# Cross-attention with top-16 selection: candidates of two row tiles compared in one VectorE instruction, counts summed a quarter tile later

## What was changed

The comparison of a row tile with its sixteenth score (a tensor_scalar on 129 candidates) is made once for two row tiles, after the second, as a tensor_tensor on 258 candidates with the two sixteenth scores broadcast. The result tile loses its division in thirds. The sum of the counted row and the check of it each come one quarter tile later in VectorE's order.

```diff
-                reach = [sbuf(s, f"reach{r}", [P, NT, 3, THIRD + 1], BF16) for r in range(2)]
+                reach = [sbuf(s, f"reach{r}", [P, NT, NCAND + 1], BF16) for r in range(2)]
...
                             dve.wait_ge(s_top, at(FT * n + 3))
                             dve.sem_inc(s_held, 1)
-                            nc.vector.tensor_scalar(reach[r][:, w, :, 0:THIRD],
-                                                    cand[:, w, :].rearrange("p (a b) -> p a b", a=3),
-                                                    b[:, 7:8], None, ALU.is_ge).then_inc(s_cmp, 1)
+                            if w % 2 == 1:
+                                two = slice(w - 1, w + 1)
+                                nc.vector.tensor_tensor(reach[r][:, two, 0:NCAND], cand[:, two, :],
+                                                        next8[r][:, two, 7:8].to_broadcast([P, 2, NCAND]),
+                                                        ALU.is_ge).then_inc(s_cmp, 2)
...
-                                if w == 2 and part == 2:
+                                if w == 2 and part == 3:
                                     check(u, k)
...
-                                if w == 2 and part == 0:
+                                if w == 2 and part == 1:
                                     count(u, k)
...
-                            nc.tensor.matmul(psC, onesb[:, :], reach[r][:, w, :, 0:THIRD], start=(w == 0), stop=(w == NT - 1),
+                            nc.tensor.matmul(psC, onesb[:, :], reach[r][:, w, 0:NCAND], start=(w == 0), stop=(w == NT - 1),
```

More of the change, by code:

```diff
@@ L986, in cross_attention @@
             NCAND = NCH * 8 + 1
-            THIRD = NCAND // 3
             RUN = -(-LC // NCH)
```

## The program it belongs to

```python
scores = jnp.einsum('bqhd,bkhd->bhqk', q, k) / jnp.sqrt(jnp.float32(D))
top_s, top_i = jax.lax.top_k(scores, TOPK)          # TOPK = 16 of 1601
attn = jax.nn.softmax(top_s, axis=-1)
vg = jnp.take_along_axis(v_bh[:, :, None, :, :], top_i[..., None], axis=3)
o = jnp.einsum('bhqk,bhqkd->bqhd', attn, vg).reshape(B, L, C)
```

## Where the time went without the edit

| | us |
|---|---|
| median of 3 runs (lowest, highest) | 1584.13 (1579.43, 1588.28) |
| profiled execution, its own time | 1582.86 |
| profiled execution, span | 1581.0 |
| TensorE (PE) busy | 1329.7 |
| VectorE (DVE) busy | 1220.7 |
| ScalarE (ACT) busy | 1018.7 |
| GpSimd (POOL) busy | 1042.0 |

### Its profile

How to read it: one execution, slowest core, us unless ns; L and a number is a source line. 1 busy time by engine, 2 the same in 40 slices (tenths; PEclk the granted TensorE clock), 3 DMA queues, 4 the chain that set the end, 5 groups by cost and what they waited for, 6 DMA issues and landing times. The chain is left out here.

```text
span 1581.0 us, 34467 instructions
## 1 busy us (share of the span) xinstructions
PE 1329.7 (84%) x10454; PEld 732.0 (46%) x10454; DVE 1220.7 (77%) x6059; ACT 1018.7 (64%) x1489; POOL 1042.0 (66%) x996
## 2 busy tenths in 40 slices
PE   5899947765688888888888888888888888689998
PEld 2666636542244444444444444444444444346665
DVE  1677746555899999999999999999999999433232
ACT  1233414411599998999999989999999999311111
POOL 0233434513689898889899889898899898651310
PEclk9999969977599999999999999999999999889999
DMA  6477699523212212222223322222222221122000
GB/s 188 144 238 242 213 253 250 153 73 106 81 43 59 57 47 58 58 47 61 58 48 90 89 49 62 56 50 59 52 52 62 57 48 46 52 106 80 14 14 14
DMA packets 228976, 139.47 MB, mean 88 GB/s; under 512 B 146711, under 2 KB 200093, under 8 KB 228253
## 3 DMA queue, kind: packets, MB, share of 16 engines
q1 hardware_dynamic: 228766, 137.07, 31.8%
HBM read 79.22 MB, written 57.81 MB: 87 GB/s over the span
## 5 line engine op out<-in xcount | busy, mean ns | idle before, releaser
L1166 DVE MAX8 cand<-S 128x8 f32<-128x101 f32 (+1 forms) x4096 | 761.0, 248 | 13.0 <-DVEq L1226 8.7
L1294 ACT ACTIVATE W<-psB 128x512 f32<-128x512 f32 (+1 forms) x832 | 467.7, 638 | 72.1 <-PE psB L1368 70.6
L1121 POOL TENSOR_SCALAR N<-S,next 128x1601 bf16<-128x1601 f32 x256 | 411.9, 1609 | 41.9 <-DVE next L1187 19.1
L1125 POOL TENSOR_SCALAR N<-N 128x1601 bf16<-128x1601 bf16 x256 | 390.9, 1527 | 49.5 <-POOL N L1121 37.5
L1276 ACT COPY S<-psS 128x1601 f32<-128x1601 f32 x256 | 389.7, 1522 | 36.4 <-PE psS L1343 25.5
L1365 PE MATMUL psB<-QX,KX 99*128 99x512 bf16 (+1 forms) x832 | 320.3, 385 | 31.9 <-POOL N L1125 24.8
L1368 PE MATMUL psB<-negbig,N 128*128 128x128 bf16 (+1 forms) x3328 | 323.2, 219 | 0.0
L1343 PE MATMUL psS<-KX,QX 96*128 96x512 bf16 (+1 forms) x1024 | 223.5, 342 | 107.6 <-ACT S L1276 96.4
L1368 PEld LDWEIGHTS psB<-negbig,N 128*128 128x128 bf16 (+1 forms) x3328 | 259.7, 99 | 99.7 <-issue 1.4
L1381 PE MATMUL psO<-W,VX 128*32 128x512 f32 x1536 | 205.3, 607 | 0.7 <-ACT W L1294 0.7
L1343 PEld LDWEIGHTS psS<-KX,QX 96*128 96x128 bf16 x1024 | 85.0, 99 | 198.2 <-ACT S L1276 119.3
(11 more groups left out here) (130 smaller groups left out, 1660.6 us busy)
## 6 DMA issues: line engine op xcount, KB each, us to landing
oc_d<-OL SPq DMA_DIRECT2D x64, 256.0 KB, 6.3
KX<-kc_d SPq DMA_DIRECT2D x64, 150.1 KB
kc_d<-spare SPq DMA_DIRECT2D x72, 128.0 KB, 2.0
vc_d<-vhc SPq DMA_DIRECT2D x4, 1664.0 KB, 6.9
VX<-vc_d SPq DMA_DIRECT2D x64, 104.0 KB
KX<-kc_d SPq DMA_DIRECT2D x64, 100.1 KB
cs<-in_ctx_dram SPq DMA_DIRECT2D x4, 1536.0 KB
K<-ks_d SPq DMA_DIRECT2D x16, 384.0 KB, 5.8
```

Source lines behind the costliest of these rows:

```text
L1121: nc.gpsimd.tensor_scalar(N[r][w][:, 0:LC], S[r][w][:, 0:LC], -1.0, next8[r][:, w, 7:8], ALU.mult, ALU.add).then_inc(s_half, 1)
L1125: nc.gpsimd.tensor_scalar(N[r][w][:, 0:LC], N[r][w][:, 0:LC], FAR, 0.0, ALU.min, ALU.max).then_inc(s_pick, 1)
L1166: run = nc.vector.max(cand[:, w, 8 * c:8 * c + 8], S[r][w][:, c * RUN:min(LC, (c + 1) * RUN)])
L1294: nc.scalar.activation(W[0:rows[kt], slot(k, kt), :], psB[bank(k, j)][0:rows[kt], :], ACT.Exp).then_inc(s_e, 1)
```

## On the chip

Run time went up by 0.52%.

The kernel after the change takes 1589.68 us (median of 15 runs, 1586.17 to 1594.95) against 1580.16 us (median of 15 runs of the kernel before, 1578.14 to 1588.28). The ratio is 1.0052, with a 95% interval of 1.0040 to 1.0063: slower, by about 8 us (the two medians lie 9.5 us apart).

A forecast was written before the change was run, and what follows sets the result against it. The prediction took GpSimd to bound the cross-attention, 945 us for 64 heads; VectorE's saving of 20 us lay off the path, so at most 1.9 us could come back. It expected 1583 us, range 1574 to 1594.

The forecast's parts named there:

- the likeliest case: Whole kernel: the time stays the same, chance 0.7, against 0.1 for faster and 0.2 for slower.
- GpSimd sets the pace: Cross-attention: GpSimd takes 14.76 us a head, 945 us for 64 heads; of VectorE's saving at most 1.9 us comes back.
- The pair holds VectorE 0.34 us instead of 0.50: Comparisons in the cross-attention: 0.16 us saved a pair, 0.3 us a head, 20 us over the stage.
- VectorE has about 0.34 us a head to spare: Cross-attention, 440 to 1340 us: VectorE's 20.7 us of waits for the counts, over some 61 heads, are its spare time.
- The check ends in time for TensorE: Cross-attention: the later check ends near 912.8 us instead of 911.9, before the head's last mark at 913.1, which TensorE also needs.
- The strongest way to the other side: Comparisons beside busy GpSimd: 0.82 us each, GpSimd held up 0.2 us by each of 128, 1609 us; slower had chance 0.2.

## Afterwards

### Why the prediction was wrong

The kernel became 0.52% slower (1.0040 to 1.0063), where no difference was forecast, at 1583 us within 1574 to 1594 us. The measured 1589.68 us lies in that range, but the likeliest case was the wrong one.

**Main cause: the comparison now reads two tensors from SBUF, and such a VectorE instruction here waits until the GpSimd instruction in progress has ended.** 120 of the 128 paired comparisons were held up, and each of these ended 0.26 to 0.29 us after GpSimd's instruction, whatever its own start; undisturbed, one takes 0.41 us, on average they took 0.73. With the pair and the later order kept, but the comparison done with one tensor from SBUF and a scalar operand, it took 0.47 us each time and the kernel 1581.21 us, ratio 1.0000 (0.9984 to 1.0016) to the kernel before (1581.04 us on that chip). With the two-operand form for each tile, so four a head instead of two, the kernel took 1617.45 us in one run.

The Trainium skill, page "SBUF — State Buffer", section "SBUF: two separate sides", says that VectorE and GpSimd share a pair of SBUF ports as an exclusive lock and not as a split of bandwidth, and that a VectorE instruction with two SBUF inputs takes part in it when the GpSimd instruction reads SBUF. The trace agrees: the ends 0.26 to 0.29 us behind GpSimd's are a wait for the whole instruction and no sharing.

Point by point:

- *GpSimd sets the pace, at 14.76 us a head, and what VectorE saves is worth next to nothing.* Right. With the pair as a one-tensor instruction VectorE's pair fell from 0.49 to 0.38 us, and the time stayed (1.0000). With the later sum alone VectorE's waits for counts fell from 20.7 to 8.5 us, and the time stayed (0.9988, 0.9972 to 1.0003).
- *The pair holds VectorE 0.34 us instead of 0.50.* This step failed, and it is the main one. It took the median of a 256-element instruction with two SBUF tensors, 425 ns, for the cost here. For an undisturbed one that is about right (0.41 us), but 46 of the 48 instructions behind that median met no GpSimd instruction, and this comparison runs where GpSimd runs nearly without a pause. It held VectorE 0.65 us on average: 0.16 us more a pair instead of 0.16 less, so 0.3 us more a head. The warning stood in the trace of the kernel before, in the longest of the 48: the two that began while GpSimd worked took 1147 ns, and both ended 0.28 us after GpSimd's instruction. One of them (start us, us, engine, line, operation):

```profile
351.33 1.16 POOL L401 TENSOR_TENSOR spare<-R,spare 128x512 bf16<-128x512 f32 x1 [1.08 <-DVE spare L395]
351.62 1.15 DVE L452 TENSOR_TENSOR xs<-xs,tmp 128x256 f32<-128x256 f32 x1
```

- *VectorE has about 0.34 us a head to spare, measured by its waits for the counts.* There was spare time, and it is one reason why the loss is small, but not all of the 0.3 us came from it: between 440 and 1340 us the pairs held VectorE 18.7 us longer, and its idle time fell by 10.3 us, from 30.0 to 19.75; the rest went into a longer stage. The waits for the counts are a poor measure of it, as the later sum alone cuts them from 20.7 to 8.5 us. The spare time also lets VectorE recover when something delays it. In the kernel before, the sum of the counts came about 2.0 us after GpSimd began to split the maxima, and went back to that within a head or two of each disturbance (the inversion of a batch's sums on VectorE). In the kernel after, the first such inversion raised this distance from 1.9 to 3.4 us, and it stayed there for nine heads; in the tenth it was 4.9 us, and GpSimd lost 3 us. Why VectorE no longer caught up isn't shown.
- *The check ends in time for TensorE.* This failed, not through the quarter tile, since with the later order alone TensorE has no wait for the check. With VectorE behind, TensorE waited 11.5 us for it between 440 and 1340 us, 21 times. Twice TensorE's clock fell to the lower of its two levels behind such idle time (granted clock 0.50 from 884 to 885 us, 0.57 on average from 1241 to 1245 us, where the kernel before had 1.00), and both of these heads ended with a wait of 3 us of GpSimd for TensorE. The fall of the clock isn't needed for a loss: with the pair and the old order the clock was 1.00 from 440 to 1340 us, and that execution took 1594.71 us.
- *The strongest way to the other side: a slow instruction beside a busy GpSimd, which is itself held up 0.2 us by each, 1609 us.* It named the right instruction and the right neighbour, with too small a chance (0.2 for any slowdown), but both terms were off in kind or size. It scaled 3267 ns with the number of elements to 0.82 us; that this is near the 0.73 us measured is luck, since what is added to the 0.41 us is what is left of GpSimd's instruction, and no rate: with 129 elements instead of 258 the mean was still 0.545 us. GpSimd's share was a tenth of the 0.2 us: its first marks took 2.7 us more in all, 0.02 us for each of 128 comparisons. The comparison's last 0.26 to 0.29 us fall in large part into the 0.1 to 0.2 us pauses between GpSimd's instructions, which fits that.

The 7.3 us that the profiled cross-attention lost add up on GpSimd: 2.7 us on longer first marks, 5.1 us of longer idling before them, less 0.5 us on its second instruction. The waits for TensorE account for the idling: 8.8 us against 3.6 before.

Whether the later sum and check make the loss of the pair larger stays open: the pair with the old order took 1587.95 us, ratio 1.0033 (1.0018 to 1.0048), and the intervals overlap.

### What to carry to other kernels

Before an instruction with a scalar operand is turned into one with two tensors from SBUF, look at what GpSimd runs at that moment: beside a GpSimd that is busy almost all the time, its cost is what is left of GpSimd's instruction, and its own elements after that. A duration from a stage where GpSimd idles doesn't carry over; the longest duration of like instructions (here 1147 ns against a median of 425 ns) is the warning, and a look at what GpSimd ran beside it tells why. Merging two instructions still saves time on VectorE if the merged one reads one tensor, 0.38 us instead of 0.49 us here (measured with one score for both tiles), though VectorE must also set the pace for that to show in the time.

### What the runs showed of the hardware

A VectorE instruction with two tensors from SBUF seems to start its elements only after the running GpSimd instruction has ended: 258 elements end 0.26 to 0.29 us after it, 129 elements 0.13 to 0.15 us. Held-up instructions elsewhere in the kernel before fit the same line of about 1.06 ns an element: 256 elements end 0.28 us after GpSimd's, 512 elements 0.55 us, 1024 elements 1.07 to 1.08 us. Beside the comparisons GpSimd mostly ran plain tensor_scalars of 1601 elements with one tensor input, and the pauses of 0.1 to 0.2 us between its instructions were enough for VectorE to come in at the next end every time.

The one-tensor comparison at the same place wasn't held up at all (319 to 350 ns for 129 elements, 456 to 489 ns for 258), nor were the instructions that look for the eight highest (208 to 269 ns). Nor was an instruction with two tensors of which one lies in PSUM: the gate of the MLP took 741 to 751 ns in the kernel before, and the nine of its 32 that began while GpSimd worked took 751 ns. So it isn't every instruction with two tensors that is held up.
